# Paired score quads, a shared tail transpose, split weight loads and a new VectorE order in a four-layer axial attention block

## What was changed

- Scores of a space group: the first call now does quads 0 and 1 of tile 0 and then quad 2 of both tiles; the second does quads 0 and 1 of tile 1. The places in PSUM stay.
- The norms "s" and "2" write their rows in another order: tile 1's 192 channels, then tile 0's last 64, then tile 0's first 128. VectorE does this in three instructions in place of two; one transpose then covers the last 64 channels of both tiles, and ScalarE copies them in one instruction in place of two. The norm "t" stays as it was.
- Wo_t for the next layer is loaded on SyncE's queue late in the space stage. W1 and its tail go in two halves each and W2 in three parts, one part a step, in time steps 4 to 10 (before: steps 7 to 9); Wo_s goes in step 11 (before: 6) and b2 in step 12 (before: 10).
- VectorE's order where the stages meet changes: the sum, inverse and normalising of a second tile whose exp ScalarE takes in the next step move into that next step; the maximum of the first space group's first tile comes ahead of the transpose of the last time group; the residual and statistics of a row come ahead of that transpose, too.
- In one step of each layer (k = 19, by its number in GROUPS + 3) TensorE transposes softmax weights ahead of the out projection.

```diff
--- before.py
+++ after.py
@@ -142,6 +142,7 @@
         self.k = k
         self.closing = self.mlp and not self.now_s
         self.alone = self.closing and not self.old_s
+        self.ahead = k == GROUPS + 3
         self.v_soon, self.v_late = beside and soon, beside and not soon
 
     @staticmethod
@@ -226,7 +227,7 @@
         rs_t = sb("rs_t", [P, GT * HEADS])
         rs_s = [sb(f"rs_s{t}", [P, HEADS]) for t in range(GT)]
 
-        xn = {k: [sb(f"xn_{k}", [P, GT * D + TAIL])] for k in "s2"}
+        xn = {k: [sb(f"xn_{k}", [P, GT * D])] for k in "s2"}
         xn["t"] = [sb(f"xn_t{u}", [P, GT * D]) for u in range(2)]
         st = {k: [sb(f"st_{k}{u}", [P, GT, 6]) for u in range(2)] for k in "s2t"}
         mv = {k: [sb(f"mv_{k}{u}", [P, GT, 2]) for u in range(2)] for k in "s2t"}
@@ -303,7 +304,7 @@
         s_xres, s_fin, s_out = sem("input_reloaded"), sem("result_ready"), sem("out_written")
 
         QKV_DMAS = 8
-        WT_DMAS, WB_DMAS, WM_DMAS = QKV_DMAS, QKV_DMAS + 4, 4
+        WT_DMAS, WB_DMAS, WM_DMAS = QKV_DMAS, QKV_DMAS + 4, 8
         STAGE_DMAS = 3
         GAIN_DMAS = 18
         NT0 = GROUPS
@@ -329,6 +330,11 @@
             queue.dma_start(main[:, at:at + hi - lo], wide(name, l, 0, P, lo, hi)).then_inc(done, 16)
             queue.dma_start(tails[:, at:at + hi - lo], w[name][bass.ds(l, 1), P:D, lo:hi].to_broadcast([GT, TAIL, hi - lo]))\
                  .then_inc(done, 16)
+
+        def load_wo(queue, kind, l):
+            queue.dma_start(wo[kind][0:CH, :, :], chunks(f"Wo_{kind}", l)).then_inc(s_wb, 16)
+
+            queue.dma_start(wo[kind][CH:CH + 1, 0, :], w[f"bo_{kind}"][bass.ds(l, 1), :]).then_inc(s_wb, 16)
 
         def load_qkv(queue, kind, l, done):
             q, k, v = (f"W{m}_{kind}" for m in "qkv")
@@ -356,8 +362,12 @@
         def flat(k, g):
             return xn[k][g.u if k == "t" else 0]
 
-        def normal(k, g):
-            return flat(k, g)[:, 0:GT * D].rearrange("p (t d) -> p t d", t=GT)
+        def pieces(k, t):
+
+
+            if k == "t":
+                return ((0, D, t * D),)
+            return ((0, D, 0),) if t == 1 else ((0, P, D + TAIL), (P, D, D))
 
         def v_bank(g, t):
             return bank((Y0 if g.apart else X0) + t, 0, D)
@@ -388,6 +398,11 @@
                         sp.dma_start(xres, xr).then_inc(s_xres, 16)
                     else:
                         load_qkv(sp, "t", l + 1, s_wt)
+                if s.now_s and s.now.c == GROUPS - 2 and not s.now.last_layer:
+                    l = s.now.l + 1
+                    sp.wait_ge(wo_mm["t"], l * GROUPS)
+                    apart(sp)
+                    load_wo(sp, "t", l)
                 if s.now_s and s.now.c == GROUPS - 1 and not s.now.last_layer:
                     l = s.now.l + 1
                     sp.wait_ge(v_mm, l * LAYER_ATT)
@@ -396,6 +411,7 @@
 
             load_qkv(sp, "t", 0, s_wt)
             load_qkv(sp, "s", 0, s_wb)
+            load_wo(sp, "t", 0)
 
             def stage_time(g):
                 if g.has(2):
@@ -464,11 +480,12 @@
 
             def turn(k, g, dst):
 
+
                 for t in range(GT):
-                    pe.transpose(bank(dst, t * P, (t + 1) * P), normal(k, g)[:, t, 0:P], ident[:, :])
-                for t in range(GT):
-                    at = t * D + (TAIL if k == "t" or t == 0 else P)
-                    mm = pe.transpose(bank(dst, GTOK + t * P, GTOK + (t + 1) * P), flat(k, g)[:, at:at + P],
+                    at = pieces(k, t)[0][2]
+                    pe.transpose(bank(dst, t * P, (t + 1) * P), flat(k, g)[:, at:at + P], ident[:, :])
+                for j, at in enumerate((TAIL, D + TAIL) if k == "t" else (P,)):
+                    mm = pe.transpose(bank(dst, GTOK + j * P, GTOK + (j + 1) * P), flat(k, g)[:, at:at + P],
                                       ident[:, :])
                 mm.then_inc(tr_mm[k], 1)
 
@@ -578,14 +595,15 @@
                                  kb[rows, :, col:col + seq], start=True, stop=True)
 
             def scores_space(g, t):
+
                 if t == 0:
                     scores_ready(g)
                 pe.wait_ge(sub_done, g.tile(t))
                 apart(pe)
-                for quads in ((0, 1), (2,)):
+                for four in (((0, 0), (0, 1)), ((0, 2), (1, 2))) if t == 0 else (((1, 0), (1, 1)),):
                     for s in range(SSEQ):
-                        for j in quads:
-                            mm = score(g, t, j, s, L, (S0 * BANK) + t * (QUAD * L) + quad_at(t, j) * (QUAD * L))
+                        for tile, j in four:
+                            mm = score(g, tile, j, s, L, S0 * BANK + (tile + quad_at(tile, j)) * (QUAD * L))
                 mm.then_inc(s_mm, 1)
 
             def turn_weights(g, t, end_row):
@@ -699,11 +717,13 @@
                 mm.then_inc(w2_mm, 1)
 
             def step(s):
+                if s.ahead:
+                    turn_weights(s.old, 0, None)
                 if s.mlp and not s.alone:
                     out_projection_space(s.mlp)
                 if s.prev_proj:
                     turn_space(s.prev_proj)
-                if s.old_s and s.mlp:
+                if s.old_s and s.mlp and not s.ahead:
                     turn_weights(s.old, 0, s.end_row)
                 if s.new:
                     qk_main(s.new)
@@ -854,9 +874,11 @@
 
                     dve.wait_ge(tr_mm[k], n)
                 for t in range(GT):
-                    ins = dve.tensor_scalar(normal(k, g)[:, t, :],
-                                            h[:, bass.ds(g.n * GT + t, 1), :].rearrange("p o d -> p (o d)"),
-                                            mv[k][g.u][:, t, 0:1], rstd[k][g.u][:, t:t + 1], ALU.subtract, ALU.mult)
+                    for lo, hi, at in pieces(k, t):
+                        ins = dve.tensor_scalar(flat(k, g)[:, at:at + hi - lo],
+                                                h[:, bass.ds(g.n * GT + t, 1), lo:hi].rearrange("p o d -> p (o d)"),
+                                                mv[k][g.u][:, t, 0:1], rstd[k][g.u][:, t:t + 1],
+                                                ALU.subtract, ALU.mult)
                 ins.then_inc(xnd[k], 1)
 
             def residual(k, g):
@@ -947,18 +969,23 @@
                 if s.mlp:
                     residual("s", s.mlp)
                     stats("2", s.mlp)
+                if s.old_s and s.exp_behind(s.k - 1):
+                    sum_inverse(s.old, 1, 1, rs_s[1])
+                    normal_space(s.old, 1)
                 if s.end:
                     normalise("t", s.end)
                 if s.mlp:
                     normalise("2", s.mlp)
-                if s.old_t:
-                    turn_time(s.old)
+                if s.old_t and s.now_s:
+                    max_sub(s.now, 0, 1)
                 if s.proj and not s.mlp:
                     residual("t", s.proj)
                     stats("s", s.proj)
-                    if s.now_t:
-                        normalise("s", s.proj)
-                if s.now:
+                if s.old_t:
+                    turn_time(s.old)
+                if s.proj and s.now_t:
+                    normalise("s", s.proj)
+                if s.now and not (s.old_t and s.now_s):
                     max_sub(s.now, 0, 2 if s.now_t else 1)
                 if s.proj and s.mlp:
                     residual("t", s.proj)
@@ -974,8 +1001,9 @@
                     normal_space(s.now, 0)
                     if not s.mlp:
                         max_sub(s.now, 1, 1)
-                    sum_inverse(s.now, 1, 1, rs_s[1])
-                    normal_space(s.now, 1)
+                    if not s.exp_behind(s.k):
+                        sum_inverse(s.now, 1, 1, rs_s[1])
+                        normal_space(s.now, 1)
 
 
             stats("t", Group(INIT, "s", 0, 0, 2))
@@ -1032,11 +1060,9 @@
                         act.wait_ge(w1_mm, g.N * 2)
                     src, arr, dst = Y0, 4, x3
                 apart(act)
-                for rows, lo, hi, into, c in ((slice(0, P), 0, GTOK, 0, 0), (tail(0), GTOK, GTOK + P, GTOK, 1),
-                                              (tail(1), GTOK + P, 2 * GTOK, GTOK, 1)):
-                    scale, offset = gain(arr, g.l, rows, c)
-                    ins = act.activation(dst[rows, into:into + hi - lo], bank(src, lo, hi)[rows, :], ACT.Identity,
-                                         scale=scale, bias=offset)
+                for c, lo, hi in ((0, 0, GTOK), (1, GTOK, GTOK + P)):
+                    scale, offset = gain(arr, g.l, slice(0, P), c)
+                    ins = act.activation(dst[:, lo:hi], bank(src, lo, hi), ACT.Identity, scale=scale, bias=offset)
                 ins.then_inc(x_cp[k], 1)
 
             def qk_copy(g):
@@ -1118,23 +1144,25 @@
             def load_weights(s):
 
                 l, c = s.now.l, s.now.c
-                if c == 5:
+                if c == 4:
                     act.wait_ge(x_cp["t"], l * GROUPS + GROUPS)
```

(28 more changed lines are left out.)

## What the kernel has to compute

```python
def block(h, p):
    x = _layer_norm(h, lts, ltb)
    h = h + _axial_attn(x, wq_t, wk_t, wv_t, wo_t, bot, 'time')
    x = _layer_norm(h, lss, lsb)
    h = h + _axial_attn(x, wq_s, wk_s, wv_s, wo_s, bos, 'space')
    x = _layer_norm(h, l2s, l2b)
    ff = jax.nn.gelu(x @ w1 + bb1) @ w2 + bb2        # 192 -> 768 -> 192
    return (h + ff, None)
# _axial_attn: q, k, v = x@Wq, x@Wk, x@Wv by head; softmax(q k^T / 4) v; @ Wo + bo
x = x + layers(_gn(x))                               # layers: block, four times
```

## Baseline

| what | before |
|---|---|
| time, median of 3 runs (range) | 2012.86 us (2011.11 to 2013.12) |
| the profiled execution: its time, its span | 1999.42 us, 1997.7 us |
| TensorE matmul busy (PE) | 1809.2 us, 91% |
| TensorE weight load busy (PEld) | 1576.0 us, 79% |
| VectorE (DVE) / ScalarE (ACT) / GpSimd (POOL) busy | 1240.5 / 1264.5 / 727.4 us |
| share of PE in the chain that ended last | 72% (ACT, DMA, DVE and issue 5% each) |
| 860 to 880 us (space stage): PE, DVE, ACT busy; DMA share | 20.00, 14.23, 15.90 of 20 us; 0.04 |
| 840 to 860 us (space stage): PE, DVE, ACT busy; DMA share | 20.00, 14.22, 15.56 of 20 us; 0.04 |
| 620 to 640 us (time stage): PE, DVE, ACT busy; DMA share | 15.16, 9.16, 7.08 of 20 us; 0.36 |
| TensorE's longest total wait on one source | 37.7 us, for the DMA ptt<-p |

### One profiled run, no edit

The page is one execution under the profiler, slowest core; times in us unless marked ns, Lnnn a source line. Parts: engine busy times, 40 slices in busy tenths (PEclk is TensorE's granted clock), DMA queues, the critical chain, the costliest instruction groups (busy, mean ns, idle before and its releaser), DMA issues.

```text
span 1997.7 us, 57928 instructions
## 1 busy us (share of the span) xinstructions
PE 1809.2 (91%) x22080; PEld 1576.0 (79%) x22080; DVE 1240.5 (62%) x2536; ACT 1264.5 (63%) x3140; POOL 727.4 (36%) x1373
## 2 busy tenths in 40 slices
PE   6688899999988889999988888999998898999996
PEld 3576689898876768989877667898887776898986
DVE  4655766766445567777645566767654557666661
ACT  2454577778644557777854456877775555777772
POOL 4565422323245523232335542323233652323220
PEclk8799999999998989999999999999999998999998
DMA  4133100000013210000003320000001332000000
GB/s 88 29 98 100 49 10 10 14 6 8 23 47 107 75 33 14 10 14 2 22 21 83 100 63 10 14 10 10 6 25 36 108 83 84 13 10 25 26 13 17
DMA packets 82805, 75.48 MB, mean 38 GB/s; under 512 B 21072, under 2 KB 73304, under 8 KB 82520
## 3 DMA queue, kind: packets, MB, share of 16 engines
q1 hardware_dynamic: 76032, 64.56, 12.3%
q10 hardware_dynamic: 6488, 7.09, 1.2%
HBM read 18.13 MB, written 3.15 MB: 11 GB/s over the span
## 4 chain that ended last, share of the span: by engine, by line
PE 72%; ACT 5%; DMA 5%; DVE 5%; issue 5%; POOL 4%; SPq 3%; ACTq 0%; DVEq 0%; POOLq 0%
PE ps L697 13%; PE ps L680 9%; PE ps L639 8%; PE ps L577 7%; PE ps L524 5%; DMA ptt<-p 5%; PE ps L686 5%; PE ps L631 4%; PE ps L598 4%; PE ps L612 4%; PE ps L530 3%; SPq L350 3%; PE ps L543 3%; PE ps L468 2%; POOL kbd L1265 2%
## 5 line engine op out<-in xcount | busy, mean ns | idle before, releaser
L1265 POOL TENSOR_SCALAR kbd<-k,mask 128x256 f32<-128x256 f32 (+1 forms) x1024 | 416.4, 432 | 235.7 <-ACT q L1054 235.7
L908 DVE TENSOR_REDUCE sm<-p 128x12 f32<-128x768 f32 (+1 forms) x192 | 182.5, 950 | 154.2 <-ACT p L1078 154.0
L697 PE MATMUL ps<-w,gt 128*128 128x192 f32 x1536 | 270.0, 333 | 7.0 <-ACT ot_all L1094 5.0
L697 PEld LDWEIGHTS ps<-w,gt 128*128 128x128 f32 x1536 | 251.9, 192 | 13.2 <-issue 5.9
L889 DVE TENSOR_REDUCE mx<-ps 128x12 f32<-128x768 f32 (+1 forms) x192 | 182.2, 949 | 114.9 <-PE ps L577 114.6
L873 DVE TENSOR_TENSOR h<-h,ps 128x384 f32<-128x384 f32 x192 | 105.2, 548 | 217.5 <-PE ps L697 169.4
L1256 POOL TENSOR_TENSOR rstd_t<-ve_t,mhalf 128x2 f32<-128x2 f32 x64 | 45.0, 703 | 506.7 <-DVE ve_t L844 506.7
L577 PE MATMUL ps<-kbd,q 64*32 64x128 f32 (+1 forms) x4608 | 203.6, 317 | 14.1 <-DVE p L900 9.9
L1078 ACT ACTIVATE p<-p 128x768 f32<-128x768 f32 x192 | 156.2, 838 | 69.3 <-DVE p L900 68.4
L900 DVE TENSOR_TENSOR p<-ps,mx 128x768 f32<-128x768 f32 x192 | 183.8, 957 | 20.5 <-DVE mx L889 1.3
L680 PEld LDWEIGHTS ps<-x,w 128*128 128x128 f32 x1536 | 176.7, 192 | 23.1 <-ACT x L1038 19.4
(11 more groups left out here) (98 smaller groups left out, 3574.2 us busy)
## 6 DMA issues: line engine op xcount, KB each, us to landing
ptt<-p SPq DMA_DIRECT2D x256, 96.0 KB
ostage<-ot_all SPq DMA_DIRECT2D x64, 192.0 KB, 2.6
stage<-xt_all SPq DMA_DIRECT2D x64, 128.0 KB, 2.0
stage<-xt_all SPq DMA_DIRECT2D x128, 32.0 KB, 1.9
h<-in_x SPq DMA_DIRECT2D x8, 384.0 KB, 6.0
xt_all<-in_x SPq DMA_DIRECT2D x1, 3072.0 KB, 13.1
out<-h SPq DMA_DIRECT2D x16, 192.0 KB, 2.0
w<-in_L_conv_W ACTq DMA_DIRECT2D x4, 576.0 KB
```

Of the source, the lines that this page charges most:

```text
L697: mm = pe.matmul(bank(O0, t * D, (t + 1) * D), gt[g.u][:, m, t * P:(t + 1) * P], w2[:, m, :], start=(m == 0), stop=(m == MT - 1))
L908: dve.tensor_reduce(sm[:, 0:heads], pr[g.u][t][:, :].rearrange("p (h k) -> p h k", h=heads), AX.X, ALU.add).then_inc(sum_done, inc)
L1265: ins = pool.tensor_scalar(kb[:, j, :], k[:, :], mask[:, j:j + 1], 0.0, ALU.mult, ALU.add)
```

## Timing with the edit

Faster: a run takes 3.6% less time than it did.

| what | before | after |
|---|---|---|
| time, median (range) | 2011.98 us (2008.39 to 2013.12) | 1938.72 us (1936.85 to 1943.93) |
| ratio, 95% interval | | 0.9643, 0.9619 to 0.9666 |
| span of the profiled execution | 1997.7 us | 1935.1 us |

The kernel is 73 us faster. The profiled executions differ by 62.6 us only: that of before, 1999.42 us, lies about 13 us under its own median.

A forecast was written before the change was run, and what follows sets the result against it. TensorE alone was taken to set the pace in the saturated space stage. Savings of 32 (TensorE's work), 12 (loads) and 8 us (turns) summed to 52 us, so 1961 us, range 1936 to 1987.

The forecast's parts named there:

- TensorE's work: Saturated space steps: one transpose fewer per norm and one score slot fewer save 0.67 us a step, 32 us in all.
- the loads: Time stage: smaller weight-load pieces spread the delay more than remove it; shorter gaps give 3 us a layer, 12 us.
- the turns between the stages: Phase turns: merged layer norm copy, one 0.454 us ScalarE instruction fewer, and changed VectorE order give 2 us a layer, 8 us.
- The way to a slower kernel: Extra normalise instruction, about 0.2 us 128 times, on every step's path; saved TensorE time becomes waits: 2038 us; slower 0.04.

## Afterwards

### Why the prediction's range held and two of its terms did not

The main cause of the measured 73 us is VectorE's order of work where the time stage passes into the space stage. With the order of before put back alone the changed kernel took 1987.09 us in place of 1938.72; with the new order alone the kernel before fell from 2014.01 to 1965.54 us. Both are 48 us. The prediction, 1961 us with a range of 1936 to 1987, holds the measured 1938.72, 2.7 us above its lower end. Its sum was 32 us for TensorE's work, 12 for the loads and 8 for the turns between the stages; measured were 27 to 31, 6 to 11 and 48. That the range held was luck in part, since one term was six times too small.

**TensorE's work in the steady steps: the mechanism was right, the size a little high.** The prediction said that TensorE alone sets the pace there and that a step loses 0.67 us, by one transpose for each of two norms (0.22 us) and one slot of scores (0.45 us). The step fell from 20.39 to 19.75 us, 0.64. A transpose is 0.11 us from start to start, and the second score call takes 0.66 us in place of 1.09. Over the layers the steady part fell from 899.8 to 872.8 us, 27 where 32 was forecast: three of the twelve steps of a layer, where the next layer begins, lose only 0.24 to 0.51 us, and in the last layer the 27 count nine steps. The paired scores, shared transposes and merged copies alone took the kernel before from 2011.65 to 1980.90 us, 31 us less.

**The turns: the step that failed, by its size.** The prediction set "2 us a layer, 8 us" on the shorter copy and the new VectorE order together, at the turns between time and space stage. The order alone was worth 48 us, 12 us a layer. The paired scores, shared transposes and merged copies alone gave nothing at the turns: the two stages there took 201.0 and 206.4 us in place of 198.8 and 204.6. The waits that the order fills stand in the trace of the kernel before, but the prediction took no row of VectorE into account there. In the last time steps of a layer, those that also project (k = 13 to 15), VectorE stood 1.69 us for GpSimd's scaled weights and then 0.88 us for GpSimd's inverse deviation, and TensorE waited up to 2.56 us behind it. With residual and statistics ahead of the transpose both waits of VectorE are gone, and one such step of the second layer went from 12.61 to 8.59 us. Putting only these two behind the transpose again cost 32 us. The rest, 13 us by the ratios and 16 by the medians, is the second tile's sum, which no longer waits 2.30 us for an exp that ScalarE takes one step later, and the maximum that comes ahead of the last time transpose; those two were not taken apart.

The waits cost more than their own length, because the clock falls behind them. TensorE in that step of the second layer before, and the same step after, two rows each:

```profile
679.47 0.44 PE L468 MATMUL ps<-ident,xn_s 128*128 128x128 f32 x2 [2.56 <-DVE xn_s L857]
679.97 2.02 PE L524 MATMUL ps<-stage,wqk_s 128*128 128x128 f32 x12
...
662.49 0.44 PE L486 MATMUL ps<-ident,xn_s 128*128 128x128 f32 x2 [0.22 <-DVE xn_s L878]
662.87 1.50 PE L541 MATMUL ps<-stage,wqk_s 128*128 128x128 f32 x12
```

The windows of the kernel before, around a wait of 2.56 us that ends at 679.47 and in the steady part; the columns are busy us (and count) of TensorE, its weight loads, VectorE, ScalarE and GpSimd, TensorE's granted clock, the DMA share and GB/s:

```profile
680.00:684.00 4.00, 4.00 (x28) 3.55 (x27) 2.49 (x4) 2.46 (x5) 1.62 (x5) 0.60 0.28 74
...
764.00:784.00 20.00, 20.00 (x216) 17.97 (x215) 14.24 (x34) 15.89 (x36) 6.30 (x12) 1.00 0.04 11
```

And the windows of the changed kernel over the same late time steps:

```profile
660.00:666.00 6.00, 5.78 (x84) 5.05 (x83) 4.81 (x8) 3.64 (x11) 3.94 (x9) 1.00 0.28 66
668.00:675.00 7.00, 6.78 (x89) 5.82 (x88) 5.55 (x11) 5.22 (x17) 4.26 (x10) 1.00 0.26 62
```

After the wait the granted clock is 0.60, that is mostly the lower of its two levels, 1.2 GHz, and twelve projection matmuls took 2.02 us in place of 1.50. Without the wait it stays at 1.00, 2.4 GHz. Of the 4.02 us that the step lost, 2.34 are TensorE's shorter wait (0.22 in place of 2.56). The other 1.68 lie behind the wait, in the same matmuls at the higher clock and 0.11 for the transpose that went.

One such wait is left. At the first space group of the second layer TensorE still stands 2.38 us for xn_s in the changed kernel (until 682.58), and the twelve projection matmuls behind it take 2.73 us.

**The loads: a time near the forecast sum, but by luck, since the reason did not hold.** The prediction said that smaller pieces spread the delay rather than remove it and counted on 12 us from shorter gaps. With the loads of before put back the changed kernel took 1949.96 us, 11 us more by the medians and 6 by the ratios to the kernel before (0.9673 against 0.9643, intervals overlapping). The steps of the second layer that issued the whole W1 and W2 had been 8.18, 10.07 and, behind W2, 8.26 us, against 6.75 without a load; with the pieces they are 7.01 and 6.85 for W1, and 7.86, 6.91 and 6.79 for W2. Smaller pieces did remove most of this delay, where the prediction expected them to spread it. (Of the 10.07 us, 1.6 are matmuls slowed behind the wait for W1's tail just before.) What took the gain back was W1's tail, 10.85 us for the step of the whole and 10.42 and 11.50 us for the steps of its halves: each half holds up the moves about as long as the whole did. Counted above 6.75 us a step, the steps with these loads and the one behind W2 cost 10.4 us before, and the seven steps with pieces 10.1 us after. With each half as two plain transfers of 64 rows, the same bytes, the steps were 6.90 and 7.18 us and the kernel took 1909.91 us in place of 1938.72.

**The way to a slower kernel** did not come. The prediction saw it in the extra normalise instruction, 0.2 us on the path in every step, and 2038 us. That instruction costs 0.40 us in the late time steps (1.40 against 1.00 us), inside a chain that lost 2.57 us of waits, and nothing in the steady steps, where no idle time shows before any TensorE row.

The parts measured one at a time add up to more than the whole: 31 for TensorE's part, 48 for the order and 6 to 11 for the loads are 85 to 90 us against 73. Their intervals are wide, about 10 us to either side for the TensorE part and 7 for the order alone. The profiled stages come nearer: 27 us in the steady part and 40 at the turns are 67 us, where the medians differ by 73 and the two profiled executions by 62.6. What of the rest is the loads and what is the spread between executions stays open.

### What to carry to other kernels

At a passage between stages, read the timeline of the engine that feeds the bound one, not the bound one's own waits alone: each idle mark with a releaser on a third engine is a place where independent work of the same step may go. The price of the wait is its length plus the slow clock behind it, here 2.34 and 1.68 us in one step. When a load is cut into pieces, look at each piece's step for itself: a transfer whose delay does not shrink with its bytes should change its form, not its size.

### What the runs showed of the hardware

Half of W1's tail, 192 KB as a broadcast of two copies of 64 rows, made a time step of the second layer 3.7 to 4.7 us longer than the 6.75 us of one without a load; the same 192 KB as two plain transfers of 64 rows made it 0.2 to 0.4 us longer, and 0.7 at most in the other layers. The half of W1 itself, also 192 KB but in 128 rows, added 0.3 us or less in the changed kernel and 0.9 at most in the run with the plain transfers. The Trainium skill, "DMA: Bandwidth & Descriptors", section "Rules for kernel authors", says that an outermost dimension smaller than 16, such as a leading broadcast of a few copies, confines the whole transfer to at most as many DMA engines. By that rule the broadcast form would use at most two of the sixteen. The trace agrees: mostly two of its packets were in flight at a time, over 6.3 us, and while TensorE waited for the moves the DMA share was 0.14 of sixteen engines, the work of about two. As two plain transfers the same packets took 2.0 us, with up to 14 in flight.

Four scores on different quarters of the array, 64 rows by 64 columns each, ran in the time of two: the first score call took 1.09 us with two products in its last slot (12 instructions in all) and 1.09 us with four (16).
